# Other banks for the turned rows and for the last tile's odd heads in an attention stream

### What is the reference?

```python
xn = layernorm(x); x = x + recurrent(xn) + experts16_top4(xn)      # block 0
xn = layernorm(x)                                                   # block 1
k = xn @ Wk                                        # one key/value head of 16
v = xn @ Wv
q = einsum('btc,qcd->bqtd', xn, Wq)                # 8 query heads of 16
wei = einsum('bqtd,bsd->bqts', q, k) * 128 ** -0.5
wei = softmax(where(causal, wei, -inf))
att = einsum('bqts,bsd->btqd', wei, v).reshape(b, t, 128) @ Wp + bp
x = x + att + experts8_top2(xn)                    # its router: softmax(xn @ Wg.T), top 2
```

### Which lines change?

- The turned rows of tiles 2 to 7 go to `p_o` and are counted among its uses; those of tiles 0 and 1 stay in `p_a`. They are turned in step 5 and their low part is made in step 6 (before, steps 4 and 5).
- The router's choice moves from step 4 to 6, the ranks from 5 to 7, their taking from 6 to 7, and the slots from step 7 to step 0 of the next tile, behind the forms of keys and queries. The third quarter of the added rows moves from step 6 to 7.
- Steps 4 and 5: the next tile's scores 5 and maxima 5 come ahead of the output and the residual; scores 7 and maxima 7 ahead of the turning and the division of the sums.
- Step 0: ScalarE stores the values ahead of the exponential.
- In the last tile, which has no next tile in `p_s`, the odd heads' shifted scores use `p_s`.

```diff
--- before.py
+++ after.py
@@ -1367,14 +1367,15 @@
                 return {(a // NQ, a % NQ): t for t, a in place.items()}
 
             LATE = range(2, N)
-            ADD_AT = [from_tile({t: NQ * (t - 3) + s for t in range(3, N)}) for s in (4, 6, 6, 7)]
+            ADD_AT = [from_tile({t: NQ * (t - 3) + s for t in range(3, N)}) for s in (4, 6, 7, 7)]
             ROOT_AT = from_tile({t: NQ * (t - 2) for t in LATE})
             REFINE_AT = from_tile({t: NQ * (t - 2) + 1 for t in LATE})
-            TURN_AT = from_tile({t: NQ * (t - 2) + 4 for t in LATE})
-            SPLIT_AT = from_tile({t: NQ * (t - 2) + 5 for t in LATE})
+            TURN_AT = from_tile({t: NQ * (t - 2) + 5 for t in LATE})
+            SPLIT_AT = from_tile({t: NQ * (t - 2) + 6 for t in LATE})
             LAST_OF = {g: group[-1] for g, group in enumerate(GROUPS1) if g > 0}
-            LOWER_AT, EXP_AT, CHOOSE_AT, RANK_AT, TAKE_AT, SLOTS_AT = [
-                {(t - 1, s): g for g, t in LAST_OF.items()} for s in (2, 3, 4, 5, 6, 7)]
+            LOWER_AT, EXP_AT, CHOOSE_AT, RANK_AT, TAKE_AT = [
+                {(t - 1, s): g for g, t in LAST_OF.items()} for s in (2, 3, 6, 7, 7)]
+            SLOTS_AT = {(t, 0): g for g, t in LAST_OF.items()}
             RANK_AT[0, 0], TAKE_AT[0, 1], SLOTS_AT[0, 4] = 0, 0, 0
 
             def bank_uses(n, s):
@@ -1394,13 +1395,13 @@
                     uses.append(("t0", n))
                 if f < N and s == 6:
                     uses.append(("m", f))
+                return uses
+
+            def side_uses(n, s):
+
+                uses = []
                 if (n, s) in TURN_AT:
                     uses.append(("x", TURN_AT[n, s]))
-                return uses
-
-            def side_uses(n, s):
-
-                uses = []
                 if (n, s) in RANK_AT:
                     uses.append(("rank", RANK_AT[n, s]))
                 if s == 1 and n + 1 < N:
@@ -1449,6 +1450,22 @@
                 kind, c, g = merge_unit(s)
                 return up1[:, 4 * g:4 * g + 4, 2 * kind + part, c * P:(c + 1) * P]
 
+            def turned(t):
+
+                return p_a if t < 2 else p_o
+
+            def turned_filled(eng, t):
+                if t < 2:
+                    bank_filled(eng, "x", t)
+                else:
+                    side_filled(eng, "x", t)
+
+            def turned_used(eng, t):
+                if t < 2:
+                    bank_used(eng, "x", t)
+                else:
+                    side_used(eng, "x", t)
+
             def form_number(what, f):
 
                 return len(FORMS) * f + FORMS.index(what)
@@ -1475,6 +1492,10 @@
 
                 b = (3, 3, 1)[k] - u % 2
                 return b, ((0,), (1,), (0, 1))[k], (b + 1) * P
+
+            def shifted_banks(n, hd):
+
+                return p_s if n == N - 1 and hd % 2 == 1 else p_st
 
             def half_cols(j):
                 return slice(j * P, (j + 1) * P)
@@ -1572,11 +1593,14 @@
                         last.then_inc(s_mw, 1)
 
                     def turn_rows(t):
-                        claim("x", t)
+                        if t < 2:
+                            claim("x", t)
+                        else:
+                            claim_sums("x", t)
                         pe.wait_ge(norm1.s_xn, J * (t + 1))
                         for j in range(J):
-                            last = nc.tensor.transpose(p_a[:, half_cols(j)], xn[:, t * J + j, :], ident[:])
-                        last.then_inc(s_pa, 1)
+                            last = nc.tensor.transpose(turned(t)[:, half_cols(j)], xn[:, t * J + j, :], ident[:])
+                        last.then_inc(s_pa if t < 2 else s_vf, 1)
 
                     def values_and_logits(f):
 
@@ -1589,7 +1613,7 @@
                         last.then_inc(s_vf, 1)
 
                     def project(what, f):
-                        bank_used(pe, "x", f)
+                        turned_used(pe, f)
                         if what == "k":
                             claim(what, f)
                             mm3(p_a[:], wk_hi[:], wk_lo[:], x_hi[:, f % XB, :], x_lo[:, f % XB, :]).then_inc(s_pa, 1)
@@ -1644,7 +1668,12 @@
                                              start=False, stop=True).then_inc(s_pl, 1)
 
                     def shifted(n, hd):
-                        if n * NQ + hd > 0:
+                        p_st = shifted_banks(n, hd)
+                        if n == N - 1 and hd == 1:
+                            pe.wait_ge(s_qm, N * HALF)
+                        elif n == N - 1 and hd > 1:
+                            pe.wait_ge(s_ex, n * NQ + hd - 1)
+                        elif n * NQ + hd > 0:
                             pe.wait_ge(s_ex, n * NQ + hd)
                         else:
                             pe.wait_ge(s_mh, 12)
@@ -1730,16 +1759,15 @@
                                     scores(f, 4)
                             if s == 4:
                                 weigh(n, 0)
+                                if front:
+                                    scores(f, 5)
                                 if back:
                                     output(n - 1)
-                                if front:
-                                    scores(f, 5)
                             if s == 5:
                                 if front:
                                     scores(f, 6)
+                                    scores(f, 7)
                                 turn_sums(n, 0)
-                                if front:
-                                    scores(f, 7)
                             if s == 6 and front:
                                 turn_maxima(f)
                             if s == 7 and front:
@@ -1805,8 +1833,8 @@
                         norm1.normalise(act, t, slice(t * J, (t + 1) * J))
 
                     def x_high(t):
-                        bank_filled(act, "x", t)
-                        nc.scalar.activation(x_hi[:, t % XB, :], p_a[:], ACT.Copy).then_inc(s_xh, 1)
+                        turned_filled(act, t)
+                        nc.scalar.activation(x_hi[:, t % XB, :], turned(t)[:], ACT.Copy).then_inc(s_xh, 1)
 
                     def high(what, f):
                         form_filled(act, what, f)
@@ -1843,7 +1871,7 @@
                         act.wait_ge(s_ss, n * NQ + hd + 1)
                         if n > 0:
                             act.wait_ge(s_pv, 2 * (n - 1) + hd // HALF + 1)
-                        nc.scalar.activation(ex[:, hd // HALF, hd % HALF, :], p_st[:, 0:5 * T // 2], ACT.Exp,
+                        nc.scalar.activation(ex[:, hd // HALF, hd % HALF, :], shifted_banks(n, hd)[:, 0:5 * T // 2], ACT.Exp,
                                              scale=SCALE).then_inc(s_ex, 1)
 
                     def sums(n, half):
@@ -1857,10 +1885,9 @@
                         for s in range(NQ):
                             if s == 0 and front:
                                 high("k", f)
+                                store_values(f)
                             exp(n, s)
                             if s == 0:
-                                if front:
-                                    store_values(f)
                                 if back:
                                     sums(n - 1, 1)
                                 if front:
@@ -1932,8 +1959,8 @@
 
                     def x_low(t):
                         dve.wait_ge(s_xh, t + 1)
-                        nc.vector.tensor_tensor(x_lo[:, t % XB, :], p_a[:], raw(x_hi[:, t % XB, :]),
-                                                ALU.subtract).then_inc(s_pad, 1)
+                        nc.vector.tensor_tensor(x_lo[:, t % XB, :], turned(t)[:], raw(x_hi[:, t % XB, :]),
+                                                ALU.subtract).then_inc(s_pad if t < 2 else s_vu, 1)
 
                     def keep_values(t):
                         side_filled(dve, "vl", t)
@@ -2023,16 +2050,16 @@
                                 maxima(f, 3)
                                 maxima(f, 4)
                             if s == 4:
+                                if front:
+                                    maxima(f, 5)
                                 if back:
                                     residual(n - 1)
-                                if front:
-                                    maxima(f, 5)
                             if s == 5:
                                 if front:
                                     maxima(f, 6)
+                                    maxima(f, 7)
                                 divide(n, 0)
                                 if front:
-                                    maxima(f, 7)
                                     split_maxima(f)
                             if (n, s) in REFINE_AT:
                                 refine_root(REFINE_AT[n, s])
```

(4 more changed lines are left out.)

### What did one profiled run look like?

How to read it: one execution, slowest core, us unless ns; L and a number is a source line. 1 busy time by engine, 2 the same in 40 slices (tenths; PEclk the granted TensorE clock), 3 DMA queues, 4 the chain that set the end, 5 groups by cost and what they waited for, 6 DMA issues and landing times. The chain is left out here.

```text
span 924.8 us, 13805 instructions
## 1 busy us (share of the span) xinstructions
PE 733.7 (79%) x4541; PEld 572.9 (62%) x4541; DVE 599.1 (65%) x1631; ACT 462.5 (50%) x689; POOL 473.7 (51%) x552
## 2 busy tenths in 40 slices
PE   3554877844999999938987978989898976999970
PEld 2552555633999998935654655656656644899870
DVE  4767699961583345658569697878877721555682
ACT  3322799762555555425354454446355453666630
POOL 1475777773454588857305777563033030006775
PEclk9999899875999999979998899788799996999995
DMA  9991111112444455554201111110000001225552
GB/s 324 343 293 35 51 48 45 49 45 78 137 138 153 150 169 170 153 136 110 72 1 35 52 54 53 36 49 24 1 24 23 2 23 57 92 92 159 159 161 81
DMA packets 71361, 89.60 MB, mean 97 GB/s; under 512 B 25208, under 2 KB 39040, under 8 KB 71168
## 3 DMA queue, kind: packets, MB, share of 16 engines
q1 hardware_dynamic: 59008, 63.59, 21.7%
q0 software_dynamic: 12288, 25.19, 9.3%
HBM read 43.40 MB, written 45.35 MB: 96 GB/s over the span
## 5 line engine op out<-in xcount | busy, mean ns | idle before, releaser
L312 POOL DMA_INDIRECT x_rows<-xn,a_index x128 | 134.4, 1050 | 71.3 <-issue 38.4
L312 POOL DMA_INDIRECT x_rows<-xn,b_index x64 | 62.3, 974 | 158.3 <-DVE b_index L266 140.6
L320 POOL DMA_INDIRECT got<-y_rows,a_index x128 | 122.7, 959 | 35.7 <-issue 34.4
L1060 PEld LDWEIGHTS e_p_y<-e_wd,e_g 128*128 128x128 f32 x1120 | 135.5, 191 | 5.6
L1060 PE MATMUL e_p_y<-e_wd,e_g 128*128 128x128 f32 x1120 | 135.9, 275 | 0.0
L1846 ACT ACTIVATE ex<-p_st 128x1280 f32<-128x1280 f32 x64 | 79.0, 1234 | 90.1 <-PE p_st L1661 90.1
L320 POOL DMA_INDIRECT z_got<-y_rows,b_index x64 | 64.3, 1004 | 104.1 <-DMA y_rows<-e_yr 87.4
L1969 DVE TENSOR_REDUCE mxs<-p_s 128x1 f32<-128x512 f32 (+2 forms) x192 | 103.1, 594 | 13.7 <-PE p_s L1619 13.6
L1082 ACT ACTIVATE e_xh<-e_p_x 128x512 fp32r<-128x512 f32 x70 | 41.8, 598 | 124.9 <-PE e_p_x L1030 124.9
L1130 DVE TENSOR_TENSOR e_yr<-e_p_y,e_wd 128x512 f32<-128x512 f32 x70 | 48.3, 691 | 72.8 <-PE e_p_y L1060 72.8
L1654 PE MATMUL p_st<-qs,kz 128*128 128x512 f32 (+3 forms) x256 | 77.9, 405 | 12.9 <-ACT ex L1846 12.9
(11 more groups left out here) (338 smaller groups left out, 1741.0 us busy)
## 6 DMA issues: line engine op xcount, KB each, us to landing
e_xt<-x_rows SPq DMA_DIRECT2D x70, 256.0 KB, 2.9
y_rows<-e_yr SPq DMA_DIRECT2D x70, 256.0 KB, 2.1
x_rows<-zeros SPq DMA_DIRECT2D x1, 6144.0 KB, 22.1
x_rows<-zeros SPq DMA_DIRECT2D x1, 5888.0 KB, 19.3
xres<-in_L_attn_x_dram SPq DMA_DIRECT2D x8, 256.0 KB, 4.6
up<-in_L_ffn_w_dram SPq DMA_DIRECT2D x1, 2048.0 KB, 28.4
x_rows<-xn,a_index POOLq DMA_INDIRECT x128
got<-y_rows,a_index POOLq DMA_INDIRECT x128, 2.5
```

The lines of the kernel that those rows point to most:

```text
L312: pool.indirect_dma_start(out=x_rows, out_offset=bass.IndirectOffsetOnAxis(ap=r.index[:, k, kk:kk + 1], axis=0), in_=xn[:, k, :], in_offse ...
L320: pool.indirect_dma_start(out=dst, out_offset=None, in_=rows, in_offset=bass.IndirectOffsetOnAxis(ap=r.index[:, k, kk:kk + 1], axis=0)).th ...
L1060: last = nc.tensor.matmul(p_y[:, i % 2, j * P:(j + 1) * P], g[:, i % 2, c, j * P:(j + 1) * P], wd[:, i % DOWNS, c * D:(c + 1) * D], start= ...
```

### How long did it take before?

| | before |
|---|---|
| time, median of 3 runs | 926.76 us (920.06 to 927.16) |
| profiled execution: time, span | 926.52 us, 924.8 us |
| PE / PEld busy | 79% / 62% |
| DVE / ACT / POOL busy | 65% / 50% / 51% |
| exponentials of the attention, first and last start | 464.0 us, 764.6 us |
| tile from 702 to 740 us: PE, DVE, ACT busy | 34.19, 27.25, 20.91 us of 38.00 |
| same, granted TensorE clock | 1.00 |
| tile from 550 to 588 us: PE, DVE, ACT busy | 31.51, 30.90, 16.69 us of 38.00 |
| same, granted TensorE clock | 0.87 |

### What happened to the run time?

The kernel now needs 0.83% less time.

The changed kernel takes 918.04 us (median of 15 runs, 915.56 to 918.81) against 926.77 us (15 runs): a ratio of 0.9917, with a 95% interval of 0.9897 to 0.9937. It is faster, by 0.8%.

What follows compares the result with a forecast made beforehand. It took TensorE, nearly full, and VectorE, close behind, to bound the attention stream, each waiting on the other through banks held once. The sum was 926.8 - 10 - 5, about 912 us, between 902 and 924.

Steps and rivals of the forecast that it cites:

- The last tile was given 5 us: Last tile's shifted scores and exponentials: odd heads get free banks, about 5 us back of 10.8 us of waits for the exponential.
- The first seven tiles were given 10 us: Attention stream: 16 us of old wait and perhaps 7 us at the residual, against 13 us of new wait: 10 us won.
- The wait for the turned rows' low part: Before the turning of the value sums, TensorE's 16.0 us wait in six tiles should go once the turned rows change bank.
- VectorE's idle time before the residual: Seven tiles, 28.1 us: a score and its maxima put ahead fill part of it, perhaps 7 us won.
- The router's steps: Slots before the first maxima, later ranks and row additions: some 2 us new wait in each of six or seven tiles, 13 us.
- The prediction's way to a slower kernel: Slots' 4.1 us wholly on the path in seven tiles, 28 against 16 and 5 won: 934 us; slower by over 1%, 0.07.
- Faster by over 1%: Whole kernel: the outcome given chance 0.62, against 0.31 for within 1% and 0.07 for slower by over 1%.

### Why the prediction had the direction right and one of its two terms wrong

**The outcome's main cause is the last tile.** There the scores of one head and the exponential of the head before took turns on one set of banks, 2.50 us from one exponential to the next. With odd heads in other banks it is 1.46 and 1.14 us, and the stretch from the first to the last exponential shrinks from 22.65 to 14.33 us, all of it ahead of the second experts. With this part alone the kernel took 915.87 us against 926.46 us (ratio 0.9885, 0.9847 to 0.9922). With all of the change but this part it took 926.9 us against 926.46 us (1.0014, 0.999 to 1.0038).

**The last tile was given 5 us; it gave 8.3 us.** The banks, and that the time lies on the path, were right. The term was sized at about half of TensorE's waits for the exponential in the whole stream, 10.8 us. In the last tile's stretch alone these waits were:

```profile
PE p_st L1654 <- ACT ex L1846: 5.0, 5, 1.3
```

They all went: TensorE's idle time there fell from 5.07 to 0.19 us. So the 5 us came as forecast, and what the term left out is the matmuls' own time: 134 matmul records took 17.58 us at a granted clock of 0.87 before, and 14.14 us at 1.00 after. 3.4 of the 8.3 us are matmuls that ran faster. The Trainium skill, "Perfetto Trace Analysis", section "Matmuls", says that independent matmul groups should rotate through different PSUM banks so that ScalarE's or VectorE's reading of one overlaps the next group's matmuls. In the last tile the trace agrees: the idle time went, 4.9 us.

**The first seven tiles were given 10 us; they gave nothing.** This is the step that failed. It took waits that end, and idle time of VectorE that is filled, for time won. One profile of each kernel shows the first seven tiles so (idle is the length less TensorE's matmul time):

| kernel | length | matmuls busy | TensorE idle |
|---|---|---|---|
| before | 277.97 us | 238.82 us | 39.15 us |
| before, with only the turned rows' bank changed | 279.10 us | 240.70 us | 38.40 us |
| before, with only scores and maxima ahead of residual and sums | 272.17 us | 229.94 us | 42.23 us |
| changed | 279.96 us | 239.12 us | 40.84 us |
| changed, without the last tile's banks | 278.66 us | 236.28 us | 42.38 us |
| changed, slots behind the second maxima | 278.99 us | 228.19 us | 50.80 us |
| changed, choice, ranks and slots a step earlier | 273.96 us | 232.66 us | 41.30 us |
| changed, three of four expert outputs not added | 267.70 us | 234.98 us | 32.72 us |

Every row has the same 1582 matmul records, so a different busy time means matmuls at another granted clock. None of the reorderings made TensorE's idle time clearly shorter; only less work for VectorE did. The step had three parts:

- *The wait for the turned rows' low part, 16.0 us, was to go, as their bank was changed.* The wait did go, but it was no gain. With the bank alone changed the kernel took 928.3 us (1.0023, 0.9996 to 1.0051), and TensorE waited 19.8 us for the maxima, where it had waited 1.6 us, 2.7 to 2.8 us at a time in the four tiles that had waited 2.4 us for the low part. The low part stood behind a choice and an addition in VectorE's order, and so did the next maxima; freeing the bank let TensorE walk to the next thing that VectorE had not done.
- *VectorE's idle time before the residual, 28.1 us, was to give 7 us once maxima went ahead.* The size was near: with that order alone the kernel was 5.0 us faster (0.9949, 0.9919 to 0.998), and tiles 0 to 4 were 6.0 us shorter. The mechanism was not the forecast one, so the near size is in part luck. VectorE's busy time is as before, but TensorE was idle 3.1 us longer, and its matmuls took 8.9 us less. Runs at the same mean granted clock took nearly the same time without and with the new order: 924.32 and 925.05 us at 0.913.
- *The router's steps were to cost 13 us of new wait.* The wait named was there: 1.60 to 1.64 us before the second scores in six tiles, as the slots (3.65 us in the tile looked at) stood before the first maxima. What it cost had only the 5.0 us of the order to be set against, not the 16 us too. Not foreseen was that VectorE would stand idle before the ranks, 16.4 us in seven tiles. With the choice, the ranks and the slots a step or so earlier in the changed kernel, that idle time was 0.8 us and the kernel took 912.59 us, 5.5 us less, but TensorE's idle time did not fall with it (40.84 and 41.30 us): the trace's gain is 6.5 us of faster matmuls, and whether the end of VectorE's idle time brought it is not shown. With only the slots moved, behind the second maxima, the kernel took 918.31 us: the wait came back, longer, at the last query projection (22.3 us in all, 3.8 us at most), and faster matmuls made up for it.

The prediction's way to a slower kernel, 934 us, had the slots' 4.1 us fall on the path whole in seven tiles. They did not: the wait behind them was at most 1.64 us a tile.

**What VectorE's load explains.** With three of four expert outputs left out of the additions, the changed kernel took 906.86 us; VectorE had 19.7 us less to do in tiles 0 to 4, and these became 12.9 us shorter, 7.7 us of it idle time of TensorE and 5.2 us faster matmuls. So in those tiles VectorE's load does hold TensorE, and a change of bank takes no work off it. Tiles 5 and 6, which have no additions, became longer, from 69.98 to 75.43 us. They took 69.95 to 70.22 us in the kernel before and the three made from it by one part of the change, and 72.40 to 76.50 us in the changed kernel and the four made from it. Most of this is TensorE's clock. The same 461 matmul records took 62.77 us at a granted clock of 1.00 before and 66.67 us at 0.95 after, 3.9 of the 5.45 us; the other 1.55 us is idle time. The windows of 2 us of the changed kernel in tile 5 (the granted clock is the third figure from the end) show where:

```profile
673.50:675.50 2.00, 1.48 (x9) 1.04 (x10) 1.76 (x10) 1.05 (x1) 0.00 (x0) 1.00 0.01 4
675.50:677.50 2.00, 1.09 (x11) 0.98 (x9) 1.73 (x15) 0.00 (x0) 0.56 (x1) 1.00 0.00 0
677.50:679.50 2.00, 1.14 (x5) 0.68 (x5) 2.00 (x4) 0.00 (x0) 1.39 (x3) 1.00 0.10 33
679.50:681.50 2.00, 2.00 (x10) 1.35 (x10) 1.86 (x9) 0.21 (x1) 1.69 (x2) 0.68 0.22 72
681.50:683.50 2.00, 2.00 (x7) 1.29 (x7) 1.88 (x4) 2.00 (x5) 1.39 (x3) 0.50 0.11 35
683.50:685.50 2.00, 2.00 (x13) 1.30 (x11) 1.18 (x2) 1.34 (x3) 1.70 (x2) 0.97 0.20 70
```

and the two waits ahead of it, with a matmul behind them:

```profile
674.02 0.48 PE L1642 MATMUL p_s<-kz,qs 128*128 128x512 f32 x1 [1.19 <-DVE qs L1985]
...
678.19 0.44 PE L1642 MATMUL p_s<-kz,qs 128*128 128x384 f32 x1 [1.60 <-DVE mxs L1996]
...
680.97 0.78 PE L1642 MATMUL p_s<-kz,qs 128*128 128x512 f32 x1
```

TensorE waits 1.19 us for the queries and 1.60 us for the maxima within 5.4 us, and the clock then falls to 0.50, its lower level of 1.2 GHz, for about 3.4 us (an estimate from the windows' 0.68, 0.50 and 0.97); a matmul of 512 columns takes 0.78 us there and 0.48 us ahead of it. In the kernel before, the clock of these two tiles is 1.00 throughout, and also with the order at the residual alone. That the waits made the clock fall is an inference from their order in time; no run changed the waits alone. The Trainium skill, "TensorE: Matmul & The Clock Gate", section "What's actually happening", has these two levels, 1.2 GHz for an idle and 2.4 GHz for a busy array. The trace agrees on the levels, with 0.50 behind the waits and 1.00 ahead of them, though TensorE is busy all through the slow stretch itself.

**The sum and the chances.** 912 us with 902 to 924 was forecast and 918.04 us came, 8.7 us won where 14.8 us were forecast. The time is within the range, but only since the range was wide and the last tile gave more than was counted: 10 us of the sum were not there. "Faster by over 1%" had the highest chance, and 0.8% came: the prediction gave the larger share of the gain to the part that had none.

**What stays open.** The parts do not add up to the last microsecond. The order alone won 5.0 us and the bank alone nothing, so by difference the rest within the first seven tiles took about 5 us back. That rest is the router's steps, the later turning, the third quarter of the added rows and the earlier storing of the values; none of these was run alone on the kernel before. In the traces it lies in tiles 5 and 6, 70.22 us with the order alone and 75.43 and 76.41 us with the whole change. Why one order of work leaves TensorE a higher clock than another is open too, though most differences within the first seven tiles are of this kind. The kernel before varies with it from run to run: its runs of 919.52 to 929.17 us had mean granted clocks of 0.917 and 0.902. Why one third of VectorE's spared work does not come off the time was not tried either. Two profiles of the same seven tiles, with and without the last tile's part, gave 279.96 and 278.66 us, and their tiles 0 to 4 204.53 and 202.25 us, so differences of some 2 us within the stream are not told apart by one profile each.

### What carries over to other kernels?

A wait names what was released last, not what would be free next: before a buffer is added, look at what the engine that releases it does next, because if the next release stands behind the same work, the wait only changes its name. Where one engine strictly alternates with another on one buffer and nothing else fills the gap, as in the last round of a pipeline, a second buffer can take nearly all of the wait away (5.07 to 0.19 us here), and buffers that the missing next round would have used are free there. Small steps of a busy engine, moved in front of what feeds the other engine, came with two costs in tiles 5 and 6: 1.55 us of idle time and 3.9 us of slower matmuls. So split a difference into idle time and the time of the same matmuls before a wait is named as its cause: here the order that won 5.0 us had more idle time, not less.

### What did the runs show of the hardware?

In the changed kernel two waits of TensorE of 1.19 and 1.60 us, some 4 us apart, were followed by about 3.4 us at a granted clock of 0.50, and in the next tile waits of 0.73 and 1.60 us likewise (0.56 and 0.58 in two windows of 2 us). Over the two tiles the same matmuls took 3.9 us longer, beside the waits themselves. The stretch ran at 1.00 before, although TensorE waited there too, 0.72 us for the queries and 1.14 us for an exponential, some 8 us apart.

How long the clock stayed low did not follow the length of the wait. In the kernel before, the wait of 2.42 us that ended at 577.04 was followed by about 10.2 us at 0.50 (windows of 2 us from 577: 0.67, 0.50, 0.50, 0.50, 0.50, 0.77; a further wait of 0.47 us lies in them). With the slots behind the second maxima, a wait of 3.84 us that ended at 560.56 was followed by about 3.4 us (from 561: 0.65, 0.50, 0.99). Both lengths are estimates from these shares. That kernel's first seven tiles had 50.80 us of idle time and matmuls of 228.19 us, the kernel before 39.15 and 238.82 us: more waiting in all did not mean a lower clock.
